# Scan attention: a bounding line in place of the running maximum, offsets added by TensorE, and the last stage's first rows inside it

## The diff under test

1. Scan attention: `o` is no longer a running maximum but a known line per channel, `min(w, 0)` per time step. So there is no maximum scan. The decay is a constant per channel (`fade`, one exponential of `min(w, 0)` per half, made ahead). For each piece PE turns the rows with plain float32 products against the identity and adds a table of offsets into the same PSUM bank, twice (for the state's exponent and for the term `u + k`); ACT takes two exponentials out of PSUM. DVE makes two scans, two sums, a reciprocal and the quotient; POOL makes the two products with `v`, except in piece 0, where DVE does.
2. The tables are made by DVE inside the SwiGLU stage, ahead of chunk 1, from a row of 0 to 127 that SP loads behind the SwiGLU weights. POOL's clearing is two small memsets, ahead of the norm.
3. The last stage: PE's rows and projection of group 0 (`rows(pe, 0)`) come ahead of the turn of group 1 of `y`. `next_moments` comes after piece 2's sums and `next_head` ahead of piece 3's reciprocal. The 8 instructions of L670 are gone; PE adds the normed rows into the output bank by a product with the identity (new L704) ahead of L705.

The core of the diff (the removed lines of the scan attention stand in the kernel above):

```diff
+            if c == 1:
+                m.early["tables"](dve)
...
+    LIMIT = 60.0
+    rows = m.work([P, P])
+    table = m.work([P, 2, KC, P])
+    fade = m.work([P, KC, G, T])
+    z_all = m.work([P, 2, PIECES, G, T])
...
+    def sync(sp):
+        sp.wait_ge(m.x_done, m.x_at(stage - 2, NB))
+        sp.dma_start(rows[:, :], m.dram["l3a_rows"].broadcast_to((P, P))).then_inc(wu_in, 16)
+
+    def make_tables(dve):
+        dve.wait_ge(wu_in, 32)
+        m.step(dve.tensor_scalar(bounds[:, :, 0], wu[:, :, 0], 0.0, None, ALU.min))
+        dve.tensor_scalar(bounds[:, :, 1], wu[:, :, 0], -1.0, 0.0, ALU.mult, ALU.min).then_inc(bounds_ready, 1)
+        dve.wait_ge(bounds_ready, 1)
+        m.wait_steps(dve)
+        for c in range(KC):
+            m.step(dve.tensor_scalar(table[:, 0, c, :], rows[:, :], bounds[:, c, 1:2], None, ALU.mult))
+        m.wait_steps(dve)
+        for c in range(KC):
+            m.step(dve.tensor_scalar(table[:, 1, c, :], table[:, 0, c, :], bounds[:, c, 1:2], wu[:, c, 1:2], ALU.subtract, ALU.add))
+        m.wait_steps(dve)
+        dve.tensor_scalar(table[:, 1, :, :], table[:, 1, :, :], -LIMIT, LIMIT, ALU.max, ALU.min).then_inc(tables, 1)
...
     def gpsimd(pool):
+        pool.wait_ge(m.x_done, m.x_at(stage - 2, NB))
+        pool.memset(z_all[:, :, :, :, 0:1], 0.0).then_inc(edges, 1)
+        pool.memset(fade[:, :, :, 0:1], 0.0).then_inc(edges, 1)
         norm.gpsimd(pool, 0)
+        norm.gpsimd(pool, 1)
+        for n in range(1, PIECES):
+            pool.wait_ge(num_ready, n)
+            pool.wait_ge(edges, 2)
+            pool.wait_ge(exps, 2 * n + 1)
+            pool.tensor_tensor(here(zv[n]), here(z[n]), values(n), ALU.mult).then_inc(weighted, 1)
+            pool.wait_ge(exps, 2 * n + 2)
+            pool.tensor_tensor(ev[n], e[n], values(n), ALU.mult).then_inc(weighted, 1)
...
+    def scalar(act):
+        act.wait_ge(bounds_ready, 1)
         for c in range(KC):
+            act.activation(here(fade[:, c, :, :]), m.ident.unsqueeze(1).broadcast_to((P, G, P)), ACT.Exp, bias=bounds[:, c, 0:1], scale=0.0).then_inc(faded, 1)
         for n in range(PIECES):
+            for kind, into in enumerate((here(z[n]), e[n])):
+                act.wait_ge(raw, 2 * n + kind + 1)
+                act.activation(into, in_blocks(m.bank[2 * (n % 2) + kind][:, :], G), ACT.Exp).then_inc(exps, 1)
...
+        def sums(n):
+            Q, S = q_sum[n % 2], p_sum[n % 2]
+            dve.wait_ge(edges, 2)
+            dve.wait_ge(faded, KC)
+            dve.wait_ge(exps, 2 * n + 1)
+            if n == 0:
+                m.step(dve.tensor_tensor(here(zv[n]), here(z[n]), values(n), ALU.mult))
+            m.step(dve.tensor_tensor_scan(row(Q), row(fade[:, n % KC, :, :]), row(z[n]), 0.0, ALU.mult, ALU.add))
+            if n:
+                dve.wait_ge(weighted, 2 * n - 1)
+            else:
+                m.wait_steps(dve)
+            m.step(dve.tensor_tensor_scan(row(S), row(fade[:, n % KC, :, :]), row(zv[n]), 0.0, ALU.mult, ALU.add))
+            dve.wait_ge(exps, 2 * n + 2)
+            if n:
+                dve.wait_ge(weighted, 2 * n)
+            else:
+                m.step(dve.tensor_tensor(ev[n], e[n], values(n), ALU.mult))
+            m.wait_steps(dve)
+            m.step(dve.tensor_tensor(e[n], e[n], past(Q), ALU.add))
+            dve.tensor_tensor(ev[n], ev[n], past(S), ALU.add).then_inc(num_ready, 1)
+
+        def quotient(n):
+            m.wait_steps(dve)
+            m.step(dve.reciprocal(e[n], e[n]))
+            m.wait_steps(dve)
+            dve.wait_ge(num_ready, n + 1)
+            dve.tensor_tensor(y[n], ev[n], e[n], ALU.mult).then_inc(y_ready, 1)
...
+        for n in range(PIECES):
+            sums(n)
+            if n == KC:
+                add(0)
+                next_moments(dve, 0)
+            elif n == PIECES - 1:
+                next_head(dve)
+            quotient(n)
...
+        def exponents(n):
+            g, c = divmod(n, KC)
             pe.wait_ge(norm.xn, norm.xn_at(G * g + G))
+            after(pe, exps, 2 * n - 2)
+            for kind in range(2):
+                bank = m.bank[2 * (n % 2) + kind]
                 for j in range(G):
+                    pe.matmul(bank[:, j * P:(j + 1) * P], m.xn_all[:, G * g + j, c * P:(c + 1) * P], m.ident, start=j == 0, stop=False, skip_group_check=True)
+                pe.matmul(bank[:, :], m.ident, table[:, kind, c, :].unsqueeze(1).broadcast_to((P, G, P)), start=False, stop=True, skip_group_check=True).then_inc(raw, 1)
...
+        pe.wait_ge(tables, 1)
+        for n in range(PIECES):
+            exponents(n)
+        turn(0)
+        pe.wait_ge(exps, 2 * PIECES)
+        m.early["rows"](pe)
+        turn(1)
...
+    def rows(pe, g):
+        if g == 0:
+            pe.wait_ge(loaded, 16 * LOADS)
+        pe.wait_ge(norm.xn, norm.xn_at(G * g + G))
+        for c in range(KC):
+            for j in range(G):
+                mm = pe.transpose(xt_banks[g][:, (c * G + j) * P:(c * G + j + 1) * P], xn[g][:, j, c * P:(c + 1) * P], m.ident)
+        mm.then_inc(xt_raw, 1)
+        pe.wait_ge(xt_ready, g + 1)
+        for j in range(G):
+            after(pe, proj_ready, G * (g - 1) + j + 1)
+            for c in range(KC):
+                mm = pe.matmul(proj_bank(j), xt[:, c, G * g + j, :], W[:, c, :], start=c == 0, stop=c == KC - 1)
+            mm.then_inc(projected, 1)
...
+                if not first:
+                    pe.matmul(out_bank(j), m.ident, xn[g][:, j, :], start=True, stop=False)
+                mm = pe.matmul(out_bank(j), hidden_t[g][:, j, :], up[:, :], start=first, stop=not first)
...
-        if not first:
-
-            dve.wait_ge(norm.xn, norm.xn_at(NB))
-            for b in range(NB):
-                m.step(dve.scalar_tensor_tensor(m.X[:, b, :], xn[b // G][:, b % G, :], gate, m.X[:, b, :], ALU.mult, ALU.add))
...
+        if first:
+            pe.wait_ge(m.x_done, m.x_at(stage, 0))
+            rows(pe, 0)
+        rows(pe, 1)
+    if not first:
+        m.early["rows"] = lambda pe: rows(pe, 0)
```

More of the change, by code:

```diff
@@ L1601, in l3_attention @@
[L1601 to L1607, removed]
+    bounds = m.sb("l3a_bounds", [P, KC, 2])
+    rows = m.work([P, P])
+    table = m.work([P, 2, KC, P])
+    fade = m.work([P, KC, G, T])
+    z_all = m.work([P, 2, PIECES, G, T])
@@ new lines, in l3_attention @@
+    z = [z_all[:, 0, n, :, :] for n in range(PIECES)]
+    zv = [z_all[:, 1, n, :, :] for n in range(PIECES)]
+    assert m.used["f"] <= L2F_ARENA
+    m.used["f"] = L2F_ARENA
+    e = [m.work([P, G, P]) for _ in range(PIECES)]
+    ev = [m.work([P, G, P]) for _ in range(PIECES)]
+    q_sum = [m.work([P, G, T]) for _ in range(2)]
+    p_sum = [m.work([P, G, T]) for _ in range(2)]
+    wu_in, edges, bounds_ready, tables, faded = s("wu_in"), s("edges"), s("bounds"), s("tables"), s("faded")
+    raw, exps, weighted, num_ready = s("raw"), s("exps"), s("weighted"), s("num")
@@ L1609, in load @@
+    y_ready, turned = s("y"), s("turned")
+    row = lambda t: t.rearrange("p b t -> p (b t)")
+    past = lambda t: t[:, :, 0:P]
+    here = lambda t: t[:, :, 1:T]
+    values = lambda n: m.CT[:, n % KC, n // KC * G:n // KC * G + G, :]
+    y = ev
     def load(sp):
         sp.dma_start(wu[:, :, :], m.dram["l3a_wu"].rearrange("p (c k) -> p c k", c=KC)).then_inc(wu_in, 16)
[L1612 to L1618, removed]
+    def sync(sp):
+        sp.wait_ge(m.x_done, m.x_at(stage - 2, NB))
+        sp.dma_start(rows[:, :], m.dram["l3a_rows"].broadcast_to((P, P))).then_inc(wu_in, 16)
@@ L1734, in tensor @@
-        for q in range(NB // 2):
-            pe.wait_ge(y_ready, KC * (2 * q // G + 1))
-            for j in range(2):
-                for c in range(KC):
-                    mm = pe.transpose(m.bank[4 + q][:, j * D + c * P:j * D + (c + 1) * P], a[c][:, 2 * q + j, :], m.ident)
-            mm.then_inc(turned, 1)
-    return {"load": load, "moments": norm.moments, "head": head, "gpsimd": gpsimd, "scalar": scalar, "vector": vector, "tensor": tensor}
+                    pe.matmul(bank[:, j * P:(j + 1) * P], m.xn_all[:, G * g + j, c * P:(c + 1) * P], m.ident, start=j == 0, stop=False, skip_group_check=True)
@@ new lines, in exponents, with turn @@
+                pe.matmul(bank[:, :], m.ident, table[:, kind, c, :].unsqueeze(1).broadcast_to((P, G, P)), start=False, stop=True, skip_group_check=True).then_inc(raw, 1)
+        def turn(g):
+            for q in range(G // 2 * g, G // 2 * (g + 1)):
+                pe.wait_ge(y_ready, KC * (g + 1))
+                for j in range(2):
+                    for c in range(KC):
+                        mm = pe.transpose(m.bank[4 + q][:, j * D + c * P:j * D + (c + 1) * P], y[KC * g + c][:, 2 * (q % 2) + j, :], m.ident)
+                mm.then_inc(turned, 1)
@@ L1744, in program @@
+        pe.wait_ge(tables, 1)
[5 more added lines that the diff above has]
+        turn(1)
+    m.early["tables"] = make_tables
```

(1 more changed line is left out.)

108 lines of the change are left out of this document (3 added, 105 removed).

## The program it belongs to

```python
def _wkv(w, u, k, v):                      # scan attention: k = layernorm(x), v = ctx, w, u of 256 channels
    def step(carry, kv_t):
        p, q, o = carry                    # o is the running maximum, starts at -1e38
        kt, vt = kv_t
        no = jnp.maximum(o, u + kt)
        A = jnp.exp(o - no); E = jnp.exp(u + kt - no)
        y = (A * p + E * vt) / (A * q + E)
        no2 = jnp.maximum(w + o, kt)
        A2 = jnp.exp(w + o - no2); E2 = jnp.exp(kt - no2)
        return ((A2 * p + E2 * vt, A2 * q + E2, no2), y)
...
def _L3_ffn_ref(x, router_w, experts_down, experts_up):   # last stage; x here is layernorm(x)
    logits = jnp.einsum('bsd,ed->bse', x, router_w)
    w, idx = jax.lax.top_k(logits, K)
    w = jax.nn.softmax(w, axis=-1)
    ...
    out = x + jnp.einsum('bser,bse,erd->bsd', h, w_full, experts_up)
...
x = x + jnp.tanh(g_xattn[3]) * _L3_xattn_ref(8, 128, 256, L3_xattn_w, L3_xattn_u, _layernorm(x), ctx_2048)
x = x + jnp.tanh(g_ffn[3]) * _L3_ffn_ref(_layernorm(x), ...)
```

## Where the time went without the edit

| | us |
|---|---|
| median of 3 runs (lowest, highest) | 529.79 (529.57, 538.13) |
| the profiled execution's own time | 531.87 |
| its span, first to last instruction | 529.8 |
| busy over the span: PE, DVE, ACT, POOL | 401.8, 347.9, 206.8, 160.5 |
| mean granted clock of PE | 0.854 |
| scan attention, first scaling to last `X` (437.15 to 507.71): DVE, PE busy | 68.22, 7.88 |
| last stage, from there to the last `X` (507.71 to 526.37): DVE, PE busy | 16.07, 14.47 |

### Its profile

The page is one execution under the profiler, slowest core; times in us unless marked ns, Lnnn a source line. Parts: engine busy times, 40 slices in busy tenths (PEclk is TensorE's granted clock), DMA queues, the critical chain, the costliest instruction groups (busy, mean ns, idle before and its releaser), DMA issues.

```text
span 529.8 us, 6819 instructions
## 1 busy us (share of the span) xinstructions
PE 401.8 (76%) x2572; PEld 308.9 (58%) x2572; DVE 347.9 (66%) x659; ACT 206.8 (39%) x315; POOL 160.5 (30%) x171
## 2 busy tenths in 40 slices
PE   4999685599998979899999999946589982001065
PEld 2566453355554568589989989945478872001064
DVE  2646777747889842345445445586776668999986
ACT  2441024247766542444454454224066524211012
POOL 1000204974763100222122122032323105866510
PEclk9999897559999979889999999978699995555559
DMA  8600200121221001011111210020210000000002
GB/s 264 195 2 1 80 1 0 41 80 42 51 93 35 29 1 37 24 40 44 58 40 46 56 40 1 1 91 2 58 31 1 1 1 0 0 0 1 1 0 79
DMA packets 12390, 20.73 MB, mean 39 GB/s; under 512 B 2010, under 2 KB 6214, under 8 KB 12358
## 3 DMA queue, kind: packets, MB, share of 16 engines
q1 hardware_dynamic: 12358, 20.30, 12.5%
HBM read 19.18 MB, written 1.05 MB: 38 GB/s over the span
## 4 chain that ended last, share of the span: by engine, by line
PE 62%; DVE 23%; POOL 4%; issue 4%; ACT 3%; DMA 3%; SPq 1%; DVEq 0%; ACTq 0%; POOLq 0%
PE banks L1021 12%; PE banks L1023 12%; PE banks L1022 12%; PE banks L989 3%; PE banks L429 3%; DVE xn_all L182 3%; PE banks L450 3%; PE banks L685 2%; DVE stats L171 2%; DVE arena_f L838 2%; PE banks L948 2%; DMA arena_r<-arena_r 2%; PE banks L969 1%; POOL rstd L195 1%; DVE arena_f L1697 1%
## 5 line engine op out<-in xcount | busy, mean ns | idle before, releaser
L1021 PE MATMUL banks<-arena_r 128*128 128x256 f32 x248 | 70.5, 284 | 1.0 <-DVE arena_f L1196 1.0
L1022 PE MATMUL banks<-arena_r 128*128 128x256 f32 x248 | 70.3, 283 | 0.0
L1023 PE MATMUL banks<-arena_r 128*128 128x256 f32 x248 | 70.3, 283 | 0.0
L1103 POOL TENSOR_TENSOR arena_r<-arena_f,arena_r 128x512 fp32r<-128x512 f32 x25 | 33.4, 1335 | 118.3 <-ACT arena_r L1119 118.3
L1185 DVE TENSOR_TENSOR arena_r<-arena_f,arena_r 128x1024 fp32r<-128x1024 f32 x25 | 35.0, 1400 | 51.4 <-ACT arena_r L1143 51.4
L1021 PE MATMUL banks<-xt_hi,arena_r 128*128 128x512 f32 x148 | 62.4, 422 | 8.2 <-DVE xt_lo L231 6.0
L1022 PE MATMUL banks<-xt_lo,arena_r 128*128 128x512 f32 x148 | 61.1, 413 | 0.0
L1023 PE MATMUL banks<-xt_hi,arena_r 128*128 128x512 f32 x148 | 61.1, 413 | 0.0
L838 DVE TENSOR_REDUCE arena_f<-banks 128x4 f32<-128x1024 f32 x32 | 38.6, 1215 | 18.2 <-PE banks L948 18.0
L1021 PEld LDWEIGHTS banks<-arena_r 128*128 128x128 f32 x248 | 47.7, 192 | 2.5 <-DVE arena_f L1196 1.1
L1022 PEld LDWEIGHTS banks<-arena_r 128*128 128x128 f32 x248 | 47.6, 192 | 1.2
(11 more groups left out here) (215 smaller groups left out, 862.2 us busy)
## 6 DMA issues: line engine op xcount, KB each, us to landing
arena_f<-in_l1f_w SPq DMA_DIRECT2D x25, 256.0 KB, 2.6
arena_f<-in_l1a_k SPq DMA_DIRECT2D x8, 512.0 KB, 3.6
arena_f<-in_l2f_w SPq DMA_DIRECT2D x6, 384.0 KB, 3.0
CT<-in_ctx_t SPq DMA_DIRECT2D x2, 512.0 KB, 5.7
X<-in_x SPq DMA_DIRECT2D x2, 512.0 KB, 7.7
CN<-in_ctx SPq DMA_DIRECT2D x1, 1024.0 KB, 11.0
out_x<-X SPq DMA_DIRECT2D x2, 512.0 KB, 3.0
arena_f<-in_l0a_w SPq DMA_DIRECT2D x1, 768.0 KB, 7.8
```

The lines of the kernel that those rows point to most:

```text
L1021: pe.matmul(out, ll, rh, start=start, stop=False, skip_group_check=True)
L1022: pe.matmul(out, lh, rl, start=False, stop=False, skip_group_check=True)
L1023: return pe.matmul(out, lh, rh, start=False, stop=stop, skip_group_check=True)
L1103: pool.tensor_tensor(w_lo[c % PARTS][:, :], w[c % WRING][:, :], f(w_hi[c % PARTS][:, :]), ALU.subtract).then_inc(w_lo_ready, 1)
```

## A guess before measuring

DVE was taken to bound the scan attention, and PE SwiGLU. The terms, -1.85 - 23.55 + 2.5 + 3.85 + 1.5 = -17.55 us, took the median of 529.79 to 512.3 us, range 508.5 to 518.5.

## On the chip

Change in run time: -2.8%.

The changed kernel takes 514.26 us (median of 4 runs, 513.13 to 518.82) beside 530.48 (529.57 to 538.13): ratio 0.972, 95% interval 0.9658 to 0.9782. The profiled execution took 514.74, its span is 512.9. The forecast was 512.3 for the median and for the span, in a range of 508.5 to 518.5.

The account below looks back on a forecast made before the run.

Parts of the forecast that it names:

- DVE bounds the scan: Scan attention: DVE is busy 68.22 of 70.56 us, so work leaving its queue leaves the time; gain 23.55 us.
- DVE and POOL exclude each other, the reciprocal is exempt: Scan attention: operations with two SBUF operands on DVE and POOL wait for each other; the 3.35 us reciprocal does not.
- the adds and the statistics are free of it: Between pieces: adds and statistics taken as undisturbed by POOL; bound, if not, 2.4 us.
- Opening: Start of scan attention: without POOL's clearings DVE's four scalings take 1.38 instead of 3.23 us, a gain of 1.85.
- Exponents cost nothing: Scan attention: PE's exponents, about 3.9 us at half clock and 2.0 at full, stay hidden; at most 0.5 us.
- The rival of the late products: Pieces: PE stays at half clock, POOL's products fall on DVE's scans, 2.2 us more in three pieces; 518.9 us, chance 0.06.
- Turn and early rows: From last y to group 1's scaling: the turn waits for PE's early rows, 10.0 us instead of 7.5; loss 2.5.
- Last stage: From group 1's scaling to the last add: PE's outputs double to 3.9 us a group and end the stage; loss 3.85.
- Tables: SwiGLU, ahead of chunk 1: DVE waits for the row's load, then makes tables, and PE stalls; loss 1.5 us.
- The rival of the half clock in the outputs: Last stage: PE's clock rises only behind group 0's outputs, which take 7.8 us; 516.2 us, chance 0.14.

Follow-up runs that it names:

- e4: Changed kernel with POOL's two products of a piece released by the quotient of the piece before instead of by its sums; median 520.52 us, ratio 0.9727.
- e8: Changed kernel with POOL clearing four unneeded 128 x 516 tiles behind group 0's reciprocal root; 521.55 us in its one run.
- e2: Changed kernel with PE's turn of group 1 of y put ahead of the last stage's early rows; median 509.85 us, ratio 0.9585.
- e3: Changed kernel with the normed rows added on DVE again and PE's identity products out; median 508.31 us, ratio 0.9556.
- b1: Kernel before the change with only DVE's eight adds of normed rows replaced by PE's identity products; median 534.24 us, ratio 1.0039.
- e1: Changed kernel with the tables made ahead of SwiGLU chunk 2 instead of chunk 1; median 512.74 us, ratio 0.9644.
- e5: Changed kernel with 42 unused identity transposes keeping PE busy between the turn and the rows of group 1; median 513.53 us, ratio 0.9646.
- e6: Changed kernel with tables ahead of chunk 2, turn ahead of early rows and normed rows on DVE together; median 509.73 us, ratio 0.9483.
- e7: Changed kernel with the same three edits as e6, group 0's normed rows added while DVE waits for the turn; median 507.47 us, ratio 0.9508.

## Afterwards

### Why the prediction was right, and where it missed

The total was 0.65 us off in the span and 2.0 in the median, and the direction of each term was right. Part of this closeness is luck. The forecast terms together came out at -18.6 for -17.55, 1.0 us more gain than forecast, and the +1.68 ahead of SwiGLU, which was no term, took that back and more. In the median, 1.6 of the 2.0 come from the distance between the profiled execution and the median, 2.1 us in the kernel before and 0.5 here. By its steps:

- *DVE bounds the scan.* Right. The pieces were put at 36.4 us and took 36.26; 7.6 a piece, measured 7.68.
- *DVE and POOL exclude each other, the reciprocal is exempt.* Read from the earlier trace rows. The exclusion is shown by e4 and e8, the exemption by POOL's two products under the reciprocal, at 1.18 and 1.26. The condition, "two SBUF operands", was not tested: the scaling of e8 and the reciprocal both read one large tensor in SBUF and write one there, the one waited for POOL's memsets and the other did not hold POOL's products, and what makes the difference no run here shows. One claim that it rested on, that the adds and the statistics are free of it, held too: POOL's products for piece 3 ran from 466.99 on beside the adds at 466.83, which took 1.40 as in the earlier trace rows.
- *Opening.* 1.85, as forecast. e8 gives 1.58 for it with memsets of another shape.
- *Exponents cost nothing.* Right; each was somewhat cheaper than put, 3.5 and 1.75 for 3.9 and 2.0. At the full clock the four small products took 0.89 (445.47 to 446.36) for 1.07, and the 128 x 512 product, for which no row stood, 0.86 for 0.95. The rival of the late products did not come: from 445.47 on an exponent took 1.75.
- *Turn and early rows, +2.5.* Measured +2.36, and e2 shows the cause: with the turn first, 2.30 of it is gone.
- *Last stage, +3.85.* The mis-sized term: +2.83. I put a product of 256 columns at 0.49 us, a quarter of a group's 1.95, which holds the end of the last one too. In a row they come every 0.43 to 0.44, so the eight products of group 0 held PE for 3.52 and those of group 1 took 3.67, for 3.9 each: 0.6 of the missing 1.0. DVE's last add ended 0.52 behind them for 0.65, and the rest is rounding. The mechanism, PE's outputs doubled and L670's time hidden anyway, is shown by e3 and b1.
- *Tables, +1.5.* Measured +1.83, from 1.77 of waiting and 1.64 of work, less what DVE's lead over PE covered. e1 shows that all of it was this stall. The load took 3.0 us, not 2.9. It took as long as the weight load of six times the size issued 0.37 us ahead of it (3.0 too). Whether it queued behind that one or takes as long alone, no run here separates. An estimate by the Trainium skill, "DMA: Bandwidth & Descriptors", section "Anatomy of one DMA — SWDGE (gpsimd) path", whose fit is for loads issued from GpSimd while SP issued this one, is 2.15 us for 64 KB and a stall of 0.8; the measurement decides for the longer one.
- *The rival of the half clock in the outputs* did not come: the clock rose at the end of the projection (0.50 until 499.5, then 0.69, and 1.00 from 500.0). But the half clock was there in the rows and projections of both groups ahead, as forecast, and that cost: e5 takes 2.7 us off group 1's. By the Trainium skill, "TensorE: Matmul & The Clock Gate", section "HAM oscillation — how this bites in real kernels", waits between bursts bring each burst back to the slow clock; e5 agrees, with the 2.7 us of this one burst.
- *Not in the prediction at all:* the +1.68 ahead of SwiGLU, where no code changed.

### What to carry to other kernels

Read DVE's and POOL's timelines side by side: an operation whose time doubles beside the other engine's is waiting for it, and a long reciprocal, which does not wait, is the place to put POOL's work under. Work moved early on an in-order queue is judged by what it stands ahead of, and work moved to another engine by which of the two ends the stage: the two such moves here cost 2.4 and 2.6 us of what the new scan had gained. And a small load placed right behind a large one took as long to land as the large one, 3.0 us, so its reader belongs one step later.

### What the runs showed of the hardware that was not expected

The code ahead of SwiGLU is the same in all runs, and yet DVE's first step of chunk 0 began at 383.6 us in e3, 386.4 in the kernel before, 390.0 in e4 and 392.7 in e6. Between e3 and e4 PE's granted clock in the first attention stages goes with it: its mean from 55 to 85 us was 1.00 and 0.84. It is not the whole cause, since the kernel before had 0.89 there and was at chunk 0 1.7 us ahead of the changed kernel with 0.97; what the rest is stays open. This spread decides which changes under 2% show in a median. The SwiGLU stretch behind it agrees to 0.02 us (50.73 to 50.75) in the five traces in which DVE did not wait for the row, before, b1, e1, e6 and e7, though in these chunk 0 began up to 8.2 us apart.
